# Projecting queries and keys apart, and scoring them on quarters of the TensorE array

### Which function is being tuned?

```python
B, T, _ = q.shape            # q = x, k = v = ctx_1024, each (128, 64, 128)
qn = _ln(q, ln_q_g, ln_q_b)
kn = _ln(k, ln_k_g, ln_k_b)
vn = _ln(v, ln_v_g, ln_v_b)
qh = jnp.einsum('btd,hed->bhte', qn, Wq)     # H, HS, D = 16, 64, 128
kh = jnp.einsum('btd,hed->bhte', kn, Wk)
vh = jnp.einsum('btd,hed->bhte', vn, Wv)
attn = jnp.einsum('bhte,bhse->bhts', qh, kh)
attn = attn + rel_bias[idx]
p = jax.nn.softmax(attn / scale, axis=-1)
out = jnp.einsum('bhts,bhse->bhte', p, vh)
out = out.transpose(0, 2, 1, 3).reshape(B, T, H * HS)
x = q + out @ fc_w.T + fc_b
h = _ln(x, ln2_g, ln2_b)
x = x + jax.nn.gelu(h @ W1.T + b1, approximate=False) @ W2.T + b2
# second layer: a small cross attention (keys and values ctx_1024, queries x), a 4-wide gelu layer,
# and a self attention of its result, joined at the end
```

### What does the change do?

The weights of keys and queries stay apart: 16 transposes of 128x128 (two heads each) instead of 16 products, each split into a high and a low half. `keys(g, n, ...)` projects keys for n = 0 to 3 and queries for n = 4 to 7, again by three products of 256 columns, so 32 banks as before. The queries get a second copy (high half) and a subtraction (low half). The scores of a head contract over its 64 rows: each product takes 64 rows, 64 columns and 64 moving columns, and the four of a pair of heads lie on the four quarters of the array; a tile's two banks are filled together, one with the even and one with the odd heads. All `keep_warm` calls but one (2 products near the start) are gone. The loads of weights are cut by matrix and half, and the order of the work on every engine and the banks of all stages are laid anew. The order of the three products in a sum, low half of the weights first, stands in both kernels.

```diff
-            def prep_m(part, *freed):
...
-                for k in range(n):
-                    for par in range(2):
-                        b, _ = M_AT[part][par]
-                        last = mm(bank[b][:, k * D:(k + 1) * D], half(kq_s, par)[:, q, 0, first + k, :],
-                                  half(kq_s, par)[:, q, 1, first + k, :], start=True, stop=True)
+            def prep_m(s, freed):
...
+                for k in range(n):
+                    last = transpose(to[:, k * P:(k + 1) * P], kq_s[:, q, a, first + k, :], ident[:])
+                last.then_inc(done, 1)
...
-                    mm(dst, m_lo[:, hp, par, :], kn_hi[:, g, :], start=True, stop=False)
-                    mm(dst, m_hi[:, hp, par, :], kn_hi[:, g, :], start=False, stop=False)
...
-                    last = mm(dst, m_hi[:, hp, par, :], kn_lo[:, g, :], start=False, stop=True)
+                a, first = n // (HP // 2), 2 * n % HP
+                low, high = ((kn_lo[:, g, :], kn_hi[:, g, :]), (qn_lo[:, g % 2, :], qn_hi[:, g % 2, :]))[a]
...
+                for k in range(2):
+                    dst = to[:, k * GT:(k + 1) * GT]
+                    mm(dst, w_lo[:, a, first + k, :], high, start=True, stop=False)
+                    mm(dst, w_hi[:, a, first + k, :], high, start=False, stop=False)
...
+                    last = mm(dst, w_hi[:, a, first + k, :], low, start=False, stop=True)
...
-            def scores(t, n, freed):
...
-                for par in range(2):
-                    at = j * P + par * SEQ
-                    last = mm(half(to, par), qn[:, g, at:at + SEQ], kbuf[:, g % 2, n * HP:(n + 1) * HP, at:at + SEQ],
-                              start=True, stop=True)
-                last.then_inc(done, 1)
+            def scores(t, *freed):
...
+                to = [place(SCORES_AT[2 * t + par], freed[par]) for par in range(2)]
+                all_out(pe, k_out, range(g * HP, (g + 1) * HP))
+                for hp in range(HP):
+                    for par in range(2):
+                        b, done = to[par]
+                        keys_of, queries = half(kbuf, par)[:, g % 2, hp], half(kbuf, par)[:, g % 2, HP + hp]
+                        for q in range(2):
+                            at = j * P + q * SEQ
+                            last = mm(half(b, q)[:, hp * SEQ:(hp + 1) * SEQ], queries[:, at:at + SEQ], keys_of[:, at:at + SEQ],
+                                      start=True, stop=True)
+                        if hp == HP - 1:
+                            last.then_inc(done, 1)
...
-                activation(qn[:, g, :], from_[:, 0:GT], ACT.Identity, bias=col(QB), scale=col(QG)).then_inc(qn_ready[g], 1)
+                activation(qn[:, g % 2, :], from_[:, 0:GT], ACT.Identity, bias=col(QB), scale=col(QG)).then_inc(qn_steps[g], 1)
+                activation(qn_hi[:, g % 2, :], from_[:, 0:GT], ACT.Identity, bias=col(QB), scale=col(QG)).then_inc(qn_steps[g], 1)
...
+        def qn_low_half(engine, g):
+            engine.wait_ge(qn_steps[g], 2)
+            engine.tensor_tensor(qn_lo[:, g % 2, :], qn[:, g % 2, :], qn_hi[:, g % 2, :].bitcast(F32), ALU.subtract).then_inc(qn_steps[g], 1)
...
-            keep_warm(7, CPT_AT[2], f_out(4)); transpose_cross(2, f_out(4)); project_ctx(3, f_out(3))
-            keep_warm(1, H4_AT[2], cross_out(0)); cross_up(2, cross_out(0)); transpose_cross(4, cross_exps_out(4))
...
-            self_scores(1, c_out(0)); keep_warm(3, CN_AT[2], h4_out(3)); transpose_c(2, h4_out(3))
...
-            transpose_self(4, self_exps_out(3)); keep_warm(2, OUT_AT[3], self_probs_out(1))
-            self_attend(3, self_probs_out(1)); keep_warm(2, OUT_AT[4], self_probs_out(2))
-            self_attend(4, self_probs_out(2))
```

More of the change, by code:

```diff
@@ L98 @@
[L98 to L103, removed]
+X_AT = [(1, 1), (7, 1), (1, 10), (1, 11)]
+CTX_AT = [(2, 0), (3, 1), (0, 3), (6, 2)]
+XF_AT = [(4, 1), (0, 8), (0, 18), (5, 19)]
+W_PARTS = [(0, 0), (0, 1), (1, 0), (1, 1)]
+W_BLOCKS = [(0, 0, 2), (0, 2, 2), (1, 0, 4), (2, 0, 4), (3, 0, 4)]
@@ new lines @@
+M_AT = [(0, 0), (1, 0), (3, 0), (5, 0), (6, 0)]
+W_AT = [((6, 1), (4, 2)), ((0, 2), (5, 1))]
+BLOCK_OF = [s for s, (_, _, n) in enumerate(W_BLOCKS) for _ in range(n // 2)]
+WIDTH_AT = (1, 3)
+KEYS_AT = [(4, 0), (2, 1), (7, 0), (0, 1), (1, 2), (7, 2), (2, 2), (7, 3), (3, 2), (3, 3), (2, 3), (7, 4), (1, 4),
+           (3, 4), (2, 4), (1, 5), (5, 8), (2, 8), (0, 5), (4, 6), (1, 12), (7, 9), (2, 9), (5, 9), (5, 7), (3, 9),
+           (4, 5), (0, 6), (1, 13), (6, 5), (1, 14), (6, 7)]
+SCORES_AT = [(5, 2), (1, 6), (3, 5), (7, 5), (2, 5), (4, 3), (3, 8), (2, 7), (7, 10), (2, 10), (2, 12), (4, 9),
+             (6, 8), (0, 9), (1, 15), (5, 12)]
@@ new lines @@
+PROBS_AT = [(7, 7), (6, 4), (7, 8), (4, 7), (3, 10), (5, 11), (7, 11), (2, 11), (3, 12), (6, 11), (1, 16), (3, 14),
+            (6, 14), (4, 14), (2, 16), (1, 18)]
+VALUES_AT = [(5, 3), (1, 7), (0, 4), (7, 6), (1, 8), (3, 7), (1, 9), (5, 6), (2, 6), (3, 6), (6, 3), (5, 4), (4, 4),
+             (5, 5), (0, 7), (4, 8), (2, 13), (6, 9), (4, 11), (6, 12), (0, 10), (2, 14), (0, 12), (4, 12), (3, 11),
+             (1, 17), (7, 14), (7, 15), (6, 10), (3, 16), (2, 15), (7, 16)]
+ATTEND_AT = [(5, 10), (6, 6), (4, 10), (7, 12), (3, 15), (7, 17), (4, 15), (4, 16)]
@@ new lines @@
+HT_AT = [(7, 13), (3, 13), (7, 18), (1, 19), (5, 16)]
+DOWN_AT = [(5, 14), (0, 13), (0, 15), (7, 21), (2, 19)]
+FT_AT = [(5, 15), (6, 15), (0, 17), (5, 18), (1, 21)]
+CROSS_AT = [(2, 17), (3, 17), (6, 18), (2, 20), (7, 22)]
+CPT_AT = [(2, 18), (3, 18), (1, 22), (4, 19), (2, 21)]
+H4_AT = [(6, 17), (5, 17), (7, 23), (0, 19), (3, 21)]
+CD_AT = [(3, 20), (4, 18), (1, 23), (5, 20), (7, 24)]
+CN_AT = [(6, 19), (2, 22), (0, 20), (3, 22), (2, 23)]
+SELF_AT = [(4, 20), (6, 20), (5, 21), (7, 25), (0, 21)]
@@ new lines @@
+SPT_AT = [(1, 24), (4, 21), (4, 22), (6, 21), (7, 26)]
+OUT_AT = [(2, 24), (3, 23), (0, 22), (1, 25), (5, 22)]
+UP_AT = [(4, 13), (5, 13), (0, 11), (6, 13), (0, 14), (7, 19), (7, 20), (1, 20), (0, 16), (3, 19)]
+XKC_AT = [(4, 17)]
+CBIAS_AT = [(6, 16)]
+CROSS_ON_ACT = [3]
+KEYS_ON_ACT = [0, 2, 3, 1, 4, 6, 8, 5, 10, 12, 9, 7, 15, 14, 13, 26, 19, 20, 17, 18, 21, 29, 27, 31, 30]
+KEYS_ON_DVE = [11, 24, 16, 25, 22, 23, 28]
+VALUES_ON_ACT = [0, 1, 11, 9, 4, 13, 8, 6, 3, 12, 10, 14, 16, 17, 28, 26, 19, 27, 31]
@@ L104 @@
+VALUES_ON_DVE = [5, 7, 2, 15, 24, 21, 18, 23, 20, 22, 30, 25, 29]
+PROBS_ON_ACT = [0, 2, 1, 3, 7, 5, 4, 6, 9, 8, 13, 12, 15]
+PROBS_ON_DVE = [11, 10, 14]
+ATTENDED = [1, 0, 2, 3, 5, 4, 6, 7]
 UNIT_OF = [u for u, (_, n) in enumerate(UNITS) for _ in range(n)]
@@ L177, in xattn_kernel @@
         cn_tok = sb("cn_tok", [P, 2, NJ, D])
-        qn = sb("qn", [P, G, GT])
-        kn32 = sb("kn32", [P, G, GT])
+        qn = sb("qn", [P, 2, GT])
+        qn_hi = sb("qn_hi", [P, 2, GT], F32R)
+        qn_lo = sb("qn_lo", [P, 2, GT], F32R)
+        kn32 = sb("kn32", [P, 2, GT])
         kn_hi = sb("kn_hi", [P, G, GT], F32R)
@@ L240, in xattn_kernel @@
         ctx0_loaded = sem("ctx0_loaded")
-        kq_loaded = [sem(f"kq_loaded{part}") for part in range(len(M_PARTS))]
+        ctx1_loaded = sem("ctx1_loaded")
+        kq_loaded = [sem(f"kq_loaded{part}") for part in range(len(W_PARTS))]
         cols_loaded = sem("cols_loaded")
@@ L258, in xattn_kernel @@
         ctx_steps = [sem(f"ctx_steps{g}") for g in range(G)]
-        qn_ready = [sem(f"qn_ready{g}") for g in range(G)]
+        qn_steps = [sem(f"qn_steps{g}") for g in range(G)]
         kn_steps = [sem(f"kn_steps{g}") for g in range(G)]
@@ L266, in xattn_kernel @@
         xr_ready = [sem(f"xr_ready{g}") for g in range(G)]
-        m_steps = [[sem(f"m_steps{part}{par}") for par in range(2)] for part in range(len(M_PARTS))]
+        split_steps = [sem(f"split_steps{s}") for s in range(len(W_BLOCKS))]
         w_steps = [[sem(f"w_steps{q}{par}") for par in range(2)] for q in range(2)]
@@ L322, in of_group, with m_out @@
             return t // NJ, slice(t % NJ, t % NJ + n), slice(t % NJ * P, (t % NJ + n) * P)
-        def m_out(part, par):
-            return m_steps[part][par], 2
+        def m_out(s):
+            return split_steps[s], 2
         def w_out(q, par):
@@ L335, in x_out @@
         def x_out(g):
[L336 removed]
+            return qn_steps[g], 3
         def ctx_out(g):
@@ L512, in load_kq @@
             def load_kq(part):
-                q, first, n = M_PARTS[part]
-                heads = slice(first, first + n)
-                sp.dma_start(kq_s[:, q, :, heads], heads_kq[q, :, :, heads].rearrange("a p h d -> p a h d")).then_inc(kq_loaded[part], 16)
+                a, q = W_PARTS[part]
+                sp.dma_start(kq_s[:, q, a], heads_kq[q, a]).then_inc(kq_loaded[part], 16)
             sp.dma_start(xcs[:, 0, 1], xc[0, :, 1]).then_inc(ctx0_loaded, 16)
@@ L562, in keep_warm @@
                     mm(to[:, 0:P], idle[:], idle[:], start=True, stop=True)
-            def prep_m(part, *freed):
-                q, first, n = M_PARTS[part]
+            def prep_m(s, freed):
```

(150 more changed lines are left out.)

269 lines of the change are left out of this document (119 added, 150 removed).

### What did one profiled run look like?

One profiled execution on the slowest core, in us unless ns is written; L12 is line 12 of the kernel. 1 busy time (PEld: TensorE's weight loads), 2 busy tenths in 40 slices (PEclk: granted clock), 3 DMA queues, 4 the chain that ended last, 5 costly groups with the idle time before them and its releaser, 6 DMA issues.

```text
span 138.8 us, 4138 instructions; the slowest of 8 cores (136.5 to 138.8 us)
## 1 busy us (share of the span) xinstructions
PE 132.1 (95%) x1227; PEld 105.7 (76%) x1227; DVE 109.4 (79%) x299; ACT 90.7 (65%) x195; POOL 49.2 (35%) x72
## 2 busy tenths in 40 slices
PE   5899999899999999999999999999999999997893
PEld 5779999635647998669666638689898899975782
DVE  3387988998987966899999979759864686968663
ACT  0056897993678298307901798799038999989630
POOL 2302402306277998005040020000371123869950
PEclk9999999999999999999999999999999999999779
DMA  1899920000000000000000000000000000000013
GB/s 30 221 290 307 296 85 2 5 0 0 0 1 2 5 0 7 0 0 0 7 0 5 2 0 0 0 5 0 5 0 0 7 2 0 0 5 2 0 43 113
DMA packets 3382, 5.02 MB, mean 36 GB/s; under 512 B 413, under 2 KB 2210, under 8 KB 3362
## 3 DMA queue, kind: packets, MB, share of 16 engines
q1 hardware_dynamic: 3090, 4.50, 11.3%
q10 hardware_dynamic: 272, 0.26, 0.5%
HBM read 4.24 MB, written 0.52 MB: 34 GB/s over the span
## 4 chain that ended last, share of the span: by engine, by line
PE 83%; issue 4%; ACT 4%; DVE 3%; DMA 3%; POOL 1%; SPq 0%; DVEq 0%; ACTq 0%; POOLq 0%
PE bank L656 16%; PE bank L689 10%; PE bank L669 10%; PE bank L637 6%; PE bank L679 6%; PE bank L638 6%; PE bank L641 5%; PE bank L710 5%; PE bank L719 4%; DMA cols<-in_cols 3%; PE bank L836 2%; PE bank L587 1%; PE bank L806 1%; PE bank L796 1%; PE bank L745 1%
## 5 line engine op out<-in xcount | busy, mean ns | idle before, releaser
L637 PE MATMUL bank<-kn_hi,m_lo 128*128 128x256 f32 x64 | 19.1, 298 | 0.3 <-DVE m_lo L1124 0.3
L641 PE MATMUL bank<-kn_lo,m_hi 128*128 128x256 f32 x64 | 18.1, 282 | 0.0
L638 PE MATMUL bank<-kn_hi,m_hi 128*128 128x256 f32 x64 | 18.1, 282 | 0.0
L1442 POOL TENSOR_TENSOR c_rs<-c_mv,neg_half 128x2 f32<-128x2 f32 (+1 forms) x5 | 3.2, 636 | 40.3 <-DVE c_mv L1175 40.3
L689 PEld LDWEIGHTS bank<-vbuf,probT 128*64 128x64 f32 x256 | 14.3, 137 | 2.0 <-issue 1.3
L964 ACT ACTIVATE kbuf<-bank 128x512 f32<-128x512 f32 x25 | 14.3, 615 | 2.2 <-PE bank L641 1.8
L669 PE MATMUL bank<-kbuf,qn 128*64 128x512 f32 x64 | 15.2, 593 | 0.4 <-issue 0.4
L689 PE MATMUL bank<-vbuf,probT 128*64 128x128 f32 x256 | 15.2, 273 | 0.0
L972 ACT ACTIVATE vbuf<-bank 128x512 f32<-128x512 f32 x23 | 13.0, 599 | 2.6 <-PE bank L656 2.6
L982 ACT ACTIVATE probT<-bank 128x512 f32<-128x512 f32 x12 | 7.1, 608 | 9.0 <-PE bank L679 9.0
L656 PE MATMUL bank<-vfc_lo,vn_hi 128*64 128x512 f16 x64 | 12.7, 383 | 0.1
(11 more groups left out here) (170 smaller groups left out, 323.4 us busy)
## 6 DMA issues: line engine op xcount, KB each, us to landing
hid<-in_heads_vf SPq DMA_DIRECT2D x1, 1024.0 KB, 10.8
xcs<-in_xc SPq DMA_DIRECT2D x3, 256.0 KB, 10.9
hid<-in_heads_kq SPq DMA_DIRECT2D x1, 512.0 KB, 7.5
rows<-in_rows SPq DMA_DIRECT2D x1, 512.0 KB, 11.7
ffn<-in_ffn SPq DMA_DIRECT2D x1, 512.0 KB, 12.5
out<-hid SPq DMA_DIRECT2D x3, 128.0 KB, 2.1
xcs<-in_xc SPq DMA_DIRECT2D x2, 128.0 KB, 4.4
hid<-in_heads_kq ACTq DMA_DIRECT2D x1, 256.0 KB, 4.3
```

Of the source, the lines that this page charges most:

```text
L637: mm(dst, m_lo[:, hp, par, :], kn_hi[:, g, :], start=True, stop=False)
L638: mm(dst, m_hi[:, hp, par, :], kn_hi[:, g, :], start=False, stop=False)
L641: last = mm(dst, m_hi[:, hp, par, :], kn_lo[:, g, :], start=False, stop=True)
L1442: tt(rs, variance, neg_half[:, 0:rs.shape[1]], ALU.pow).then_inc(steps, 1)
```

### How fast was the old version?

| | before |
|---|---|
| time, median of 3 runs | 139.18 us (138.49 to 139.36) |
| the profiled execution's own time | 140.42 us |
| its span, slowest core (core 6) | 138.8 us, mean granted clock 0.988 |
| spans of the other seven cores | 136.5 to 137.1 us, clock 0.998 to 1.000 |
| PE busy (core 6) | 132.1 us, 95% |
| PE weight loads busy | 105.7 us, 76% |
| DVE busy | 109.4 us, 79% |
| ACT busy | 90.7 us, 65% |
| POOL busy | 49.2 us, 35% |
| chain that ended last: PE | 83% |
| of it `keys` (three lines) / `scores` | 17% / 10% |

### What happened to the run time?

New time over old: 1.074, so slower.

The changed kernel takes 149.81 us (median; 148.70 to 150.53), the kernel before in the same comparison 139.27 us: a ratio of 1.074, 95% interval 1.064 to 1.084. It is slower by 7.4%.

A forecast was written before the change was run, and what follows sets the result against it. PE was taken to set the time, busy for 132.1 of 138.8 us. From 139.18 us, scores 0, idle products 1.2 us gained and new work 0.2 us charged gave 138.2 us, range 133.0 to 141.0 us.

The forecast's parts named there:

- The scores: Score products on PE: 0.1 us more a tile, 1.0 us in eight, less 1.0 us for overlap, sum about 0.
- 57 ns a product: Price for score products on quarters, from 8 self-probability transpose products in 0.46 us; a tile would take 1.84 us.
- some better overlap: Score products on four quarters in turn instead of two on the diagonal: 1.0 us given back, with a wide spread.
- The case of all quarters at once: Scores at 29 ns a product need 7.4 us instead of 13.8; the time could reach 133 us.
- The zero counted for the key products: Three products of `keys` on PE keep number and shape, so no change in time was counted.
- The idle products: Tail loses 15 idle products, 2.95 us on core 0's chain for 11; part only filled waits, so 1.2 us gained.
- The new work of ACT, DVE and POOL: Queries' second copy and low half, 4.0 us of work on engines with room on the average: 0.2 us charged.
- The other side: The changed kernel is slower by over 1%, chance 0.26.
- Its strongest path: Quarters no faster than 65 ns a product, 2.8 us more, and the tail at the lower clock: 141.5 us.

### Why was the prediction wrong?

The prediction was 138.2 us, within 133 to 141 us; the time is 149.8 us.

**The main cause.** The changed kernel is slower because PE's in-order list meets one 4.2 us wait that the projected queries brought, and because PE's clock drops to half behind this and other idle stretches. The bank into which the last group's normed queries are transposed counted as free only after the low half of the previous group's queries had been formed, and that subtraction stood in DVE's list behind two normalisations (2.68 us together, one of them slowed from 340 ns to 1,935 ns), two bias additions and a sum. Counting the bank as free after its two reads, one number changed and nothing else, brought the kernel from 7.4% slower to 2.5% slower (143.43 us against 140.28 us): the wait fell to 1.3 us, now for the slowed normalisation, and the stretch at 1.2 GHz behind it went. With DVE's list put in another order as well, the new wait of 1.8 us that this brings filled with idle products, and more of them at the start and in the tail, the kernel took 140.26 us against 140.28 us for the kernel before.

**The scores: right in the mechanism, mis-sized.** The prediction took 57 ns a product from small transposes that use two diagonal quarters, allowed for some better overlap, and counted zero for the scores. A tile took 1.16 us after 1.72 us, 36 ns a product, 4.5 us less in eight tiles; a stall of 1.3 us in the middle of one tile took part of that back. The case of all quarters at once (29 ns) had been named as the way to 133 us. The measured 36 ns lie nearer to it than to 57 ns, and the time was still 149.8 us: the waits and the lower clock took more than the scores saved. The zero counted for the key products was right: they kept PE busy for 55.3 us before and for 55.2 us in the changed kernel with the wait gone and the clock held (core 0).

**The idle products: a gain that was not there.** The prediction counted 1.2 us gained for leaving out the 15 idle products of the tail, as part of their 2.95 us in the chain. Leaving just these out of the kernel before made it slower by 3.1 us (142.17 us against 139.08 us): PE stood idle near 118 us and ran at half clock from 122 to 126 us. The Trainium skill, page "TensorE: Matmul & The Clock Gate", section "Why this matters for your kernels", advises against idle gaps of PE, beyond a certain length, between bursts of products; in this run the clock of 0.50 came behind a gap of 1.3 us. In the changed kernel they weigh less: with the products back in its tail alone it took 149.27 us, 0.5 us less, which is within the spread.

**The new work of ACT, DVE and POOL: the step that failed.** The prediction charged 0.2 us for the second copies and low halves of the queries, since these engines had room on the average. The work itself, put at 4.0 us, was sized about right at 4.6 us (4 copies of 589 ns, 2 low halves of 414 ns on DVE and 2 of 732 ns on POOL). But averages do not say what waits for this work. Before, only the scores needed the queries. After, half of the key products and, through the bank, a transpose ahead of the keys stand behind them, on a PE that works through its list in order and a DVE without a pause from 45 to 52 us. The price was a wait of 4.2 us, twenty times the charge, plus the lower clock.

**The other side.** Slower was given a chance of 0.26. Its strongest path was 2.8 us more for the scores, at 65 ns a product, and the lower clock in the tail, 141.5 us together, which is outside the stated range of 133 to 141 us. The scores took 36 ns a product instead. The lower clock came, but in the middle and at the start too, and the wait of 4.2 us was not in this path. With idle products in all three places, and every wait left in, the time fell from 149.8 to 144.3 us at clocks of 0.995 and more, so holding the clock was worth 5.5 us.

**What stays open.** Without the wait and with the clock held, the changed kernel is level, not faster. Its tail is part of that: from the context's shift to the end it takes 31.1 us on core 0 (106.7 to 137.8) where the kernel before takes 29.6 us (107.1 to 136.7), with the same 15 idle products. Which of the new orders in the tail costs this was not tried. Nor was a list laid out anew for a PE with 3.7 us less work. The waits that were left when only the bank's number was changed (2.5% slower) were filled all together, and which of them counts for how much is not shown.

### What carries over to other kernels?

When a change puts a new stage in front of an in-order PE list, follow each new semaphore wait back to the instruction that ends it and to what stands ahead of that in its engine's list; the share of busy time does not show it. A bank should be freed by its last read, not by the last thing made from what was read. Judge idle products by taking them out of the kernel at hand: their own time is visible in the profile, the half clock that they keep away is not. And where idle stretches are long, remove the wait first, fill what is left.

### What did the runs show of the hardware?

- **A normalisation on DVE took nearly six times as long beside a POOL operation.** The same 128x128 operation (L435, xn) took 309 ns at best, 340 ns in the median and 1,935 ns once, on core 0 of the changed kernel. All eight cores have one such case (1,935 to 1,939 ns), and so has core 0 with the bank's number changed (1,939 ns); in the kernel before the longest on any core took 347 ns. The timeline of core 0 at that moment:

```profile
46.18 2.68 DVE L435 TENSOR_SCALAR xn<-xcs,z_mv,z_rs 128x128 f32<-128x128 f32 x2
46.18 0.73 POOL L479 TENSOR_TENSOR xcs<-xcs,rows 128x256 f32<-128x256 f32 x1
...
46.88 1.90 POOL L430 TENSOR_TENSOR prob<-prob,b_rcp 128x1024 f32<-128x1024 f32 x1
```

  POOL's product ends at 48.78 us, and DVE's next instruction begins at 48.78 us. The Trainium skill, page "SBUF — State Buffer", section "SBUF: two separate sides", says that GpSimd and some kinds of DVE operation lock a port pair that they share for a whole instruction, and that the other one waits; the trace fits this, with 1,935 ns beside a product of 1.90 us. The change moved probability products to POOL: 7 of 1.9 us or more after 3 before. That this delay is the lock was not tested by itself.

- **At one place a short wait was harmless and a longer one was not, but length alone did not decide.** At the same place in the list a wait of 4.2 us was followed by 0.50 on core 0 and a lowered clock on every core, a wait of 1.3 us by no fall on any. A wait of 1.8 us a little earlier, in the run with DVE's order changed too, was followed by a fall on two of eight cores: core 0 and core 6 stood still there for the same 1.8 us ahead of the same products, and core 0 came out at 0.50, core 6 at 1.00. And in the tail of the kernel before without its idle products, where PE stood still more often, a gap of 1.3 us near 118 us was followed by 0.50 on core 0 and a fall on every core.

- **The scores stalled in mid-stream.** PE stood for 1.3 us in the middle of a tile's 64 score instructions, put down to "issue"; the chain of the changed kernel, core 0:

```profile
29.55 1.15 PE bank L684 x61
...
32.03 0.33 PE bank L684 x3
```

  All eight cores of the changed kernel have such a stall, of 1.1 us or more. With the wait gone and idle products in the waits left, only core 3 had one (1.5 us). Its cause is not known.
